# A four-layer graph network: both adjacency matrices of a pair turned by VectorE, with a re-ordered first pass and ending

**Profile.** How to read it: one execution, slowest core, us unless ns; L and a number is a source line. 1 busy time by engine, 2 the same in 40 slices (tenths; PEclk the granted TensorE clock), 3 DMA queues, 4 the chain that set the end, 5 groups by cost and what they waited for, 6 DMA issues and landing times.

```text
span 488.4 us, 8408 instructions
## 1 busy us (share of the span) xinstructions
PE 451.6 (92%) x2898; PEld 359.6 (74%) x2898; DVE 382.4 (78%) x1213; ACT 222.2 (45%) x421; POOL 288.2 (59%) x402
## 2 busy tenths in 40 slices
PE   8678899999999999999999999999999999989590
PEld 5358578977699668977699668977699668986390
DVE  2496876979797988969797988979797988965466
ACT  3253467325753557325753557335753557312011
POOL 1153766645874768645874768645874768631722
PEclk9798999999999999999999999999999999998996
DMA  7979200930059001930159001930168001000012
GB/s 183 183 168 230 52 2 1 239 64 1 28 155 165 0 2 46 237 65 1 31 152 164 0 1 46 235 67 1 29 160 157 2 0 44 2 0 1 0 30 58
DMA packets 50799, 36.67 MB, mean 75 GB/s; under 512 B 5705, under 2 KB 42822, under 8 KB 50758
## 3 DMA queue, kind: packets, MB, share of 16 engines
q1 hardware_dynamic: 50758, 36.15, 34.7%
HBM read 31.94 MB, written 4.19 MB: 74 GB/s over the span
## 4 chain that ended last, share of the span: by engine, by line
PE 70%; DVE 13%; ACT 8%; issue 3%; POOL 2%; SPq 2%; DMA 2%; POOLq 0%; DVEq 0%; ACTq 0%
PE bank L672 12%; PE bank L530 11%; PE bank L550 8%; PE bank L583 6%; PE bank L615 5%; ACT sqT L958 4%; PE bank L784 3%; PE bank L592 3%; PE bank L817 3%; ACT hT L956 3%; PE bank L567 3%; PE bank L684 3%; DVE hT L1191 3%; PE bank L558 3%; PE bank L648 3%
## 5 line engine op out<-in xcount | busy, mean ns | idle before, releaser
L615 PE MATMUL bank<-w,hT 128*128 128x128 f32 x512 | 65.4, 279 | 4.3 <-ACT hT L1002 4.3
L583 PE MATMUL bank<-aggT,w 128*128 128x512 f32 x128 | 63.3, 621 | 4.7 <-DMA b1c<-L_gnn_b 4.7
L530 PE MATMUL bank<-adjT,x1s 128*128 128x512 f32 (+2 forms) x144 | 62.9, 560 | 3.1 <-DVE x1s L1404 3.1
L615 PEld LDWEIGHTS bank<-w,hT 128*128 128x128 f32 x512 | 61.2, 194 | 4.9 <-ACT hT L1002 4.9
L672 PE MATMUL bank<-vs,adjT 128*128 128x128 f32 x512 | 61.4, 275 | 0.0
L672 PEld LDWEIGHTS bank<-vs,adjT 128*128 128x128 f32 x512 | 59.2, 192 | 0.2 <-DVE vs L1376 0.2
L1002 ACT ACTIVATE hT<-hT,rmsc 128x512 f32<-128x512 f32 x64 | 42.6, 713 | 36.3 <-DVE hT L1191 36.3
L1658 POOL TENSOR_TENSOR x1b<-x,bl 128x512 f32<-128x512 f32 x16 | 27.9, 1743 | 36.2 <-DVE x L1399 36.2
L956 ACT ACTIVATE hT<-bank,b1c 128x512 f32<-128x512 f32 x56 | 39.8, 712 | 18.3 <-PE bank L583 18.3
L550 PE MATMUL bank<-adjT,xin 128*128 128x384 f32 (+2 forms) x192 | 45.9, 383 | 0.0
L1191 DVE TENSOR_TENSOR hT<-hT,bank 128x512 f32<-128x512 f32 x64 | 41.2, 676 | 0.7 <-PE bank L602 0.7
(11 more groups left out here) (149 smaller groups left out, 986.9 us busy)
## 6 DMA issues: line engine op xcount, KB each, us to landing
adjR<-adj SPq DMA_DIRECT2D x32, 256.0 KB, 8.5
adjn_both<-adj SPq DMA_DIRECT2D x32, 256.0 KB, 7.8
adjn_both<-adj SPq DMA_DIRECT2D x7, 1024.0 KB, 5.6
xin<-x SPq DMA_DIRECT2D x8, 256.0 KB, 6.6
xin<-x SPq DMA_DIRECT2D x32, 64.0 KB, 6.1
out<-yout SPq DMA_DIRECT2D x8, 256.0 KB, 2.3
out<-yout SPq DMA_DIRECT2D x32, 64.0 KB, 1.8
adjn_both<-adj SPq DMA_DIRECT2D x2, 512.0 KB, 4.7
```

Of the source, the lines that this page charges most:

```text
L530: last = mm(bank[3 + s][:, lo * P:hi * P], x1s[r][s][:, j, :], adjT[r][s][:, j, lo * P:hi * P], start=(j == 0), stop=(j == NB - 1))
L583: mm(hidden_bank(s, k)[:, :], w1[:, k * P:(k + 1) * P], aggT[s][:, :], start=True, stop=True).then_inc(hid_ps, 1)
L615: last = mm(b[:, i * P:(i + 1) * P], hT[s][:, k, i * P:(i + 1) * P], w2[:, k, :], start=(k == 0 and i == 0), stop=(k == HB - 1 and i == NB ...
```

**Starting point.**

| | before |
|---|---|
| profiled execution, its own time / its span | 490.35 us / 488.4 us |
| busy: TensorE matmul, VectorE, ScalarE, GpSimd | 451.6, 382.4, 222.2, 288.2 us |
| chain that ended last, by engine | TensorE 70%, VectorE 13%, ScalarE 8%, issue 3% |
| VectorE idle before the layer-3 values (L1376), ended by the matmul of L657 | 20.0 us in all |
| TensorE idle before the first hidden matmul (L583), ended by the load of `b1c` | 4.7 us, once |
| DMA moved | 36.67 MB, 75 GB/s |

**Reference program.**

```python
x = ln(x + L0(x, adj))   # agg = eps*x + adj@x; silu(rmsnorm(agg@W1 + b1) * w) @ W2 + b2
x = ln(x + L1(x, adj))   # d = (row sums of adj + 1e-5)^-0.5; (d*adj*d) @ (x@W) + b
x = ln(x + L2(x, adj))   # five groups of the first 25 nodes: two normalised graph convolutions
                         # with ReLU (128 -> 256 -> 128), fused by softmax weights
x = ln(x + L3(x, adj))   # s_out, s_in = rsqrt of column and row sums of adj;
                         # softplus(ln(x)@W_self + (I - s_out*adj*s_in)@ln(x) @ W_neigh)
```

**Modification.**

- From the second pair on, slot 0 is handled like slot 1: both adjacencies are loaded in strips (`adjR` becomes two buffers), VectorE turns both, and ScalarE makes the column sums of both. Only the first pair's slot 0 still goes over TensorE.
- VectorE's row sums move: slot 0's to the end of the pass before (`next_row_sums`), slot 1's behind the layer-1 statistics. `zero_sums` moves back too.
- First pass: the first loads are cut into blocks, `w1` and `b1c` go ahead of slot 1's strips, column sums of slot 1 come after the first silu.
- Ending: the degree powers of layer 3 (`degree_sums3`) come ahead of the variances of layer 1, and stores are cut in four.
- The fused joints of layer 2 go to bank 3 instead of 5, and `x1` shares its buffer with `r0`.

```diff
-        adjR = sb("adjR", [P, RUNS, P])
+        adjR = two("adjR", [P, RUNS, P])
...
-        x1 = two("x1", [P, NB, D])
+        x1 = r0
...
             def load(q, g):
-                sp.dma_start(adjn[0][:, :, :], graph(adj, g)).then_inc(adj_in[q][0], 16)
-                sp.dma_start(xin[q][0][:, :, :], graph(x, g)).then_inc(x_in[q][0], 16)
-                load_runs(q, g + 1)
-                load_x1(q, g + 1)
-                load_rows(q, g + 1)
+                for s in range(2):
+                    load_runs(q, s, g + s)
+                    load_x(q, s, g + s)
+                for s in range(2):
+                    load_rows(q, s, g + s)
...
-                load_runs(0, 1)
                 sp.dma_start(w1[:, :], l0_w1).then_inc(w1_in, 16)
                 sp.dma_start(b1c[:, :], l0_b1.rearrange("(k p) -> p k", p=P)).then_inc(w1_in, 16)
-                load_x1(0, 1)
+                load_runs(0, 1, 1)
+                load_x(0, 1, 1)
...
                     elif j == 0:
-                        pe.wait_ge(turn_sb, t + 1)
+                        pe.wait_ge(turn_sb, 2 * t + s)
...
-                early = EARLY if isinstance(t, int) and t == 1 else 0
-                for j in range(early):
-                    transpose_adjacency(j)
...
                 for j in range(NB):
-                    if one and not first and early + j < NB:
-                        transpose_adjacency(early + j)
                     if one and two_:
                         neighbours1(1, j)
...
                     if one and k == 1 and not first:
+                        hidden(1, 2)
                         sum_squares(0)
-                        hidden(1, 2)
...
-                    mm(bank[5][:, 0:2 * D], selw[0:GI, :], wide(og[0:GI, :, :]), start=True, stop=True).then_inc(fused_ps, 1)
+                    if one:
+                        pe.wait_ge(sq_sb, 8 * t + 8)
+                    mm(bank[3 if one else 5][:, 0:2 * D], selw[0:GI, :], wide(og[0:GI, :, :]),
+                       start=True, stop=True).then_inc(fused_ps, 1)
...
-                adjacency(range(early))
+                if t == 0:
+                    adjacency()
                 if one and two_:
                     neighbours1(0)
-                if one:
-                    adjacency(range(early, NB))
-                if one and two_:
                     neighbours1(1)
...
                 elif one:
-                    column_sums()
+                    column_sums(0)
                     neighbours0(0)
+                    column_sums(1)
...
+                def next_row_sums():
+
+                    dve.wait_ge(adj_in[r][0], 16 * QB * ((t + 1) // 2 + 1))
+                    V.tensor_reduce(sums[r][:, 0, 0, :], adjn[0][:, :, :], AX.X, ALU.add).then_inc(rowsum_sb, 1)
...
                 elif one:
-                    turn()
-                    row_sums(0)
-                    row_sums(1, 0, 2)
+                    turn(0)
+                    turn(1)
...
                     l1_residual(0)
-                    row_sums(1, 2, NB)
                     l1_residual(1)
                     l1_stats()
...
+                if one and t:
+                    row_sums(1, 0, 2)
                 if one:
                     joint_degrees()
...
                     if t:
+                        row_sums(1, 2, NB)
                         add_squares(0)
...
                     l0_stats(1)
+                if t < PAIRS - 1:
+                    next_row_sums()
...
                     G.tensor_tensor(rA[:, :, 0:1], vE[:, :, 0:1], slots(half)[:, :, 0:1], ALU.pow).then_inc(rAj_sb, 1)
+                    pool.wait_ge(tz_sb, 2 * u - 2)
+                    degree_sums3(u)
...
-                if not one:
-                    pool.wait_ge(tz_sb, 2 * u - 2)
-                    degree_sums3(u)
```

More of the change, by code:

```diff
@@ L233, in build @@
         tr_ps = sem("tr_ps")
-        run_in = [sem(f"run_in_{q}") for q in range(2)]
+        run_in = [[sem(f"run_in_{q}{s}") for s in range(2)] for q in range(2)]
         turn_sb = sem("turn_sb")
@@ L344, in build @@
         SETUP = 8
-        EARLY = 2
         block = ctx.enter_context(nc.Block())
@@ L411, in part, with load_runs, load_x, load_rows @@
                 return slice(a * Q, (a + 1) * Q)
-            def load_runs(q, g):
+            def load_runs(q, s, g):
                 for a in range(QB):
-                    sp.dma_start(adjR[part(a), :, :], runs(g, a)).then_inc(run_in[q], 16)
-            def load_x1(q, g):
+                    sp.dma_start(adjR[s][part(a), :, :], runs(g, a)).then_inc(run_in[q][s], 16)
+            def load_x(q, s, g):
                 for a in range(QB):
-                    sp.dma_start(xin[q][1][part(a), :, :], rows(x, g, a)).then_inc(x_in[q][1], 16)
-            def load_rows(q, g):
+                    sp.dma_start(xin[q][s][part(a), :, :], rows(x, g, a)).then_inc(x_in[q][s], 16)
+            def load_rows(q, s, g):
                 for a in range(QB):
-                    sp.dma_start(adjn[1][part(a), :, :], rows(adj, g, a)).then_inc(adj_in[q][1], 16)
+                    sp.dma_start(adjn[s][part(a), :, :], rows(adj, g, a)).then_inc(adj_in[q][s], 16)
             def load(q, g):
-                sp.dma_start(adjn[0][:, :, :], graph(adj, g)).then_inc(adj_in[q][0], 16)
-                sp.dma_start(xin[q][0][:, :, :], graph(x, g)).then_inc(x_in[q][0], 16)
-                load_runs(q, g + 1)
-                load_x1(q, g + 1)
-                load_rows(q, g + 1)
+                for s in range(2):
[3 more added lines that the diff above has]
+                    load_rows(q, s, g + s)
             sp.dma_start(con[:, 0:P], consts[:, 0:P]).then_inc(ident_in, 16)
             def half(half_in, at):
-                sp.dma_start(adjn[0][:, :, at:at + NODES // 2],
-                             graph(adj, 0)[:, :, at:at + NODES // 2]).then_inc(half_in, 16)
+                for k in range(NB):
+                    sp.dma_start(adjn[0][:, k, at:at + NODES // 2],
+                                 graph(adj, 0)[:, k, at:at + NODES // 2]).then_inc(half_in, 16)
             half(adj_half_in, 0)
-            sp.dma_start(xin[0][0][:, :, :], graph(x, 0)).then_inc(x_in[0][0], 16)
+            for k in range(NB):
+                sp.dma_start(xin[0][0][:, k, :], graph(x, 0)[:, k, :]).then_inc(x_in[0][0], 16)
             half(adj_in[0][0], NODES // 2)
@@ L442, in _ @@
                 sp.dma_start(epsc[:, :], row(l0_eps, 1)).then_inc(eps_in, 16)
-                load_runs(0, 1)
                 sp.dma_start(w1[:, :], l0_w1).then_inc(w1_in, 16)
                 sp.dma_start(b1c[:, :], l0_b1.rearrange("(k p) -> p k", p=P)).then_inc(w1_in, 16)
-                load_x1(0, 1)
+                load_runs(0, 1, 1)
+                load_x(0, 1, 1)
                 sp.dma_start(con[:, P:], consts[:, P:]).then_inc(con_in, 16)
-                load_rows(0, 1)
+                load_rows(0, 1, 1)
                 for dst, src in l0_loads:
@@ L460, in store @@
                 sp.wait_ge(y_sb, 4 * (2 * pair + s + 1))
[L461 to L465, removed]
+                for a in range(QB):
+                    if g == 0:
+                        sp.dma_start(graph(out, 0)[:, a, :], yout[0][:, a, :]).then_inc(y_out[0], 16)
+                    else:
+                        sp.dma_start(rows(out, g, a), yout[s][part(a), :, :]).then_inc(y_out[s], 16)
             def load_and_store(t, q):
@@ L478, in _ @@
                     store(2 * pair + s, pair, s)
-            sp.wait_ge(y_out[0], 16 * PAIRS)
-            sp.wait_ge(y_out[1], 16 * QB * PAIRS)
+            for s in range(2):
+                sp.wait_ge(y_out[s], 16 * QB * PAIRS)
         @block.tensor
@@ L508, in transpose_adjacency @@
                 def transpose_adjacency(j):
[L510 to L513, removed]
+                    if j == 0:
+                        pe.wait_ge(adj_half_in, 16 * NB)
+                    if j == NB // 2:
+                        pe.wait_ge(adj_in[0][0], 16 * NB)
                     if j >= 2:
[L515 to L521, removed]
+                        pe.wait_ge(adjT_sb, j - 1)
                     for i in range(NB):
@@ L538, in neighbours0 @@
                         pe.wait_ge(adjT_sb, j + 1)
-                    elif s == 0 and j == 0:
-                        pe.wait_ge(adjT_sb, 4 * t + 4)
                     elif j == 0:
-                        pe.wait_ge(turn_sb, t + 1)
+                        pe.wait_ge(turn_sb, 2 * t + s)
+                    if s and j == 0 and three:
+                        pe.wait_ge(tz_sb, 2 * t - 3)
+                    elif s and j == 0 and two_:
+                        pe.wait_ge(ahA_sb, t)
                     if j == 0:
-                        pe.wait_ge(x_in[q][s], (16, 16 * QB)[s] * (h + 1))
+                        pe.wait_ge(x_in[q][s], 16 * QB * (h + 1))
                         if s == 0 and two_:
@@ L709, in degrees @@
                         pe.wait_ge(con_in, 16)
```

(67 more changed lines are left out.)

**Estimate beforehand.** The prediction took TensorE to set the time in the steady state. From 488.8 us it subtracted 8 for the full pairs, 3 at the ending and 2.5 in the first pair, giving about 475.5 us, range 468 to 483.

**Effect.** Run time went up by 8.2%.

| | before | after |
|---|---|---|
| median | 488.82 us (485.35 to 489.31) | 528.46 us (526.64 to 529.29) |
| ratio, 95% interval | 1 | 1.0822 (1.0764 to 1.0881) |
| profiled execution, its own time / its span | 490.35 / 488.4 us | 526.64 / 524.6 us |
| DMA moved | 36.67 MB | 44.01 MB |

What follows compares the result with a forecast made beforehand.

Steps and rivals of the forecast that it cites:

- 8, 3 and 2.5 us: Gains forecast for the full pairs (8 us), the ending (3 us) and the first pair (2.5 us), taken from 488.8 us.
- land where VectorE waited for the joint values: Full pairs: the next pair's row sums fall into VectorE's wait for the joint values, 20.0 us over the run.
- the early wait for the first pass: First pair: the next pair's loads grow by 1 MB and VectorE waits for them early; counted within the 2.5 us gain.
- TensorE's sixteen transposes a pair: From the second pair on they leave TensorE: up to 1.78 us a pair, 1.2 left, 8 us in all.
- The ending: Layer 3's degree powers, in the chain behind the variances, move ahead of them: about 3 us gained.
- The first pass: First pair: first-layer weights, 7.75 us in the chain behind a whole adjacency load, now go first: 2.5 us gained.
- The rival named: Full pairs: VectorE's 8 us idle are dependences that don't shrink; pairs 2.3 us longer, 499 us; chance of slower 0.06.

**Why the prediction was wrong.**

The forecast was 475.5 us, faster by 13 us (its terms, 8, 3 and 2.5 us, add up to 13.5); the kernel took 528.46 us.

**The main cause.** VectorE was made to take the next pair's row sums of slot 0 at the end of a pass, ahead of work that TensorE needs at once, and the rows (the adjacency as it stands) land some 7 us after VectorE gets there. VectorE stood 49.6 us over seven passes before this one instruction, TensorE 32.1 us behind it for the layer-3 values of the joints (the first 25 nodes), and a pair went from 54.6 to 61.3 us. Two edits that take the wait away in different ways show it: with the row sums back in their own pass the kernel took 477.69 us, and with the row sums left there but slot 0's rows issued first of the pair's loads 474.66 us, against 488.6 us for the kernel before on the same chip. Of the 53.8 us between the changed kernel and the one with the rows first, TensorE's idle time for the joints is 32.1, the same wait in the first pass some 5 to 7, and the lower clock behind the wait some 12 to 14.

**The step that failed.** The prediction said that the row sums of the next pair "land where VectorE waited for the joint values", and took this as free. VectorE's wait there did exist, 20.0 us in all, 2.5 us a pass; what was not reckoned is when the data comes. The trace of before could have told it, in SyncE's timeline and VectorE's waits:

```profile
194.10 0.40 SPq L426 DMA_DIRECT2D adjn_both<-adj  x1
...
203.95 1.86 SPq L423 DMA_DIRECT2D adjn_both<-adj  x4
...
DVE vs L1376 <- PE bank L657: 20.0, 8, 2.7
```

SyncE began a pair's loads when the joint matrices were done, at 194.1 us in this pass, and issued the last at 205.8, with slot 0's rows first of all. The change puts both slots' strips (the second load of an adjacency, in pieces for the transpose) and inputs ahead of the rows: in one pass after the change loading began at 209.8 us, the rows were issued from 219.6, VectorE was there at 224.1 and the data at 232.0. Between 209.8 and 232.0 the transfers moved 4.35 MB at a mean of 196 GB/s, and about 2.6 MB of them (two adjacency matrices and two inputs) go ahead of the rows. The prediction named the early wait for the first pass only, and counted it inside a gain.

The change slowed the rows in a second way: slot 0's megabyte of rows, one transfer over all 128 partitions before, became four over 32 partitions each. Such quarters moved at 212 GB/s after, the one transfer at 373 before, so by an estimate from these two rates about 2 of the 7.1 us of wait a pass come from the cut. No run has the cut without the new order; with the rows first the quarters came in time.

**What came on top.** TensorE, idle for 5.8 us, worked on at a lower granted clock: 0.56 in the 2.6 us up to the end of the wait and 0.69 in the 7.4 us after, a mix of the two levels 1.2 and 2.4 GHz (0.50 right behind the wait, 1.00 from 240 us on), and sixteen matmul records took 3.78 us there against 1.95 us at full clock. With six matmuls on constant data in the wait the kernel took 514.14 us, so the clock cost some 12 to 14 us of the loss. The Trainium skill, "TensorE: Matmul & The Clock Gate", section "What's actually happening", says that an idle array falls to 1.2 GHz and comes back when it has been busy; this trace agrees, with 0.50 behind the idle time, 1.00 after the work that followed, and 1.00 throughout the same stretch once the gap was filled. The prediction had no term for it.

**The other terms.** TensorE's sixteen transposes a pair do come off. With the wait taken away by loading slot 0's rows first, a pair shows 52.37 us of TensorE time where before it showed 53.81, and the pass, measured between the ends of its layer-1 inputs, is 53.3 us instead of 54.6: 9.2 us over seven passes, where 8 were forecast. The ending, from the end of the last layer-1 input to the end of the span, is 46.3 us instead of 51.4: 5.1 us, where 3 were forecast; the degree powers are out of the chain. With the row sums in their own pass the same marks give 7.2 us for the seven passes and 4.2 for the ending. The first pass, forecast to gain 2.5 us, gained 3.4 with the rows first, lost 0.4 with the row sums in their own pass, and so stays open. The marks are of single profiled executions, which with the rows first lie 17.8 us below the one of before, where the medians lie 13.9 apart: the sizes are good to a microsecond or two each. In the measured kernel the same marks give 3.19 us lost in the first pass, where the wait for the row sums is too, 38.15 lost in the seven passes and 5.12 won at the ending, together the 36.2 us between the two spans.

**The rival named was the wrong one.** The slower case was put as VectorE's dependences, 2.3 us more a pair and 499 us. VectorE's busy time in a pair came out as reckoned, 48.9 us, and with the row sums in their own pass the pair took 53.75 us with the second strip transpose in it. What made it slower was an in-order wait for a transfer, which neither side of the forecast had for the full passes.

**What to carry to other kernels.**

When work moves to an idle stretch of an engine, ask of each of its inputs when it lands, and not only whether the stretch is long enough: an engine that runs its list in order passes the wait on to everything behind. A load queue's order is part of the schedule, and moving a consumer earlier means moving its load to the front; here four issues moved ahead turned an 8% loss into a 2.8% gain over the kernel before, at equal bytes. The Trainium skill, "DMA: Bandwidth & Descriptors", section "Rules for kernel authors", has it as issuing early and waiting late; the runs agree, 474.66 us with the early issue and 528.46 with the late one.

A wait of TensorE can cost more than its length: here 5.8 us of idle time took 2.0 to 2.4 us more in the clock behind it.

**What the runs showed of the hardware.**

How fast a load moves went with the partitions that one transfer writes, more than with the length of its pieces. Five rows of the DMA view, each for a stretch in which nearly all packets are of one kind: from the kernel before, slot 0's rows (196.0 to 198.5 us; one transfer of 1 MB over 128 partitions, 2 KB pieces), slot 0's input (198.6 to 199.3; one transfer over 128 partitions, 512 B pieces) and slot 1's strips (200.0 to 204.5; four transfers of 256 KB over 32 partitions each, 512 B pieces); from the kernel after, the rows of both slots (224.5 to 231.5; four transfers a slot, over 32 partitions each, 2 KB pieces) and the first adjacency (3.6 to 4.4; transfers of 128 KB over 128 partitions each, 1 KB pieces):

```profile
DMA packets 490, 0.93 MB, mean 373 GB/s; under 512 B 6, under 2 KB 54, under 8 KB 489
DMA packets 387, 0.22 MB, mean 318 GB/s; under 512 B 12, under 2 KB 367, under 8 KB 387
DMA packets 1671, 0.83 MB, mean 185 GB/s; under 512 B 55, under 2 KB 1669, under 8 KB 1671
DMA packets 839, 1.48 MB, mean 212 GB/s; under 512 B 94, under 2 KB 123, under 8 KB 839
DMA packets 302, 0.28 MB, mean 347 GB/s; under 512 B 31, under 2 KB 302, under 8 KB 302
```

Transfers over 128 partitions moved at 318 to 373 GB/s, small ones too, and those over 32 at 185 to 212, with long pieces and with short ones; between 512 B and 2 KB the length of the piece made a difference of some 15%. In this kernel a load that is cut by partitions thus holds the queue about 1.7 times as long, which makes it dear ahead of a load that is wanted soon. Why fewer partitions are slower no run here shows.

Float32 matmuls of 512 columns appear as two records each, 0.436 us apiece at the full clock: a length read from one record has to be doubled before a gap is filled with it.
